# The order of h and y on TensorE in the first stage: whole tiles against half tiles

### What is the reference?

```python
# x: (64, 32, 512)
W = W_sess[session_ids]
b = b_sess[session_ids]
h = jnp.einsum('bct,bch->bht', xm, W) + b[:, :, None]
h = jax.nn.gelu(h, approximate=False)
out = jnp.einsum('bht,hs->bst', h, W2) + b2[None, :, None]
y = out * tmask[:, None, :]
# _L0_ffn_ref on y:
logits = flat @ Wr.T                      # 4 experts, top 2, softmax: gates
mid = jnp.einsum('tf,erf->ter', flat, A)
delta = jnp.sum(gates[:, :, None] * (jnp.einsum('ter,eor->teo', mid, B) * SCALE), axis=1)
x = x + delta
# then x + L1_ffn(L1_cond(x)): products with 512 x 512 matrices and a second routing
```

### What does the change do?

layer_h and layer_y now take the half j as an argument. In one round TensorE does h half 0 of tile t, y half 0 of tile t-1, h half 1 of tile t, y half 1 of tile t-1, and then mid of tile t-2. The gather, the three rest products and the transposes that stood between h and y now stand between h half 1 and y half 1. The matmuls, the banks and the waits of each part are the same; `y_done` is still counted after half 1.

```diff
--- before.py
+++ after.py
@@ -796,19 +796,18 @@
                                   start=(k == 0), stop=(k == 1))
                 last.then_inc(g_done, 1)
 
-            def layer_h(t):
+            def layer_h(t, j):
 
                 pe.wait_ge(xl_ready, t + 1)
                 pe.wait_ge(up_ready, 2 * (t // GT) + 2)
                 pe.wait_ge(low_ready, 2 * (t // GT) + 2)
-                for j in range(2):
-                    if t >= 1:
-                        pe.wait_ge(h_ready, 2 * t + j - 1)
-                    at = (t // GT) % 2, j, t % GT
-                    mm(bank_a[j][:, :], wg_up[:, at[0], at[1], at[2], :, :].rearrange("p b h -> p (b h)"), xg[t % 3][:, j, :],
-                       start=True, stop=False)
-                    mm(bank_a[j][:, :], wg_low[:, at[0], at[1], at[2], :, :].rearrange("p b h -> p (b h)"), xg[t % 3][:, j, :],
-                       start=False, stop=True).then_inc(a_done, 1)
+                if t >= 1:
+                    pe.wait_ge(h_ready, 2 * t + j - 1)
+                at = (t // GT) % 2, j, t % GT
+                mm(bank_a[j][:, :], wg_up[:, at[0], at[1], at[2], :, :].rearrange("p b h -> p (b h)"), xg[t % 3][:, j, :],
+                   start=True, stop=False)
+                mm(bank_a[j][:, :], wg_low[:, at[0], at[1], at[2], :, :].rearrange("p b h -> p (b h)"), xg[t % 3][:, j, :],
+                   start=False, stop=True).then_inc(a_done, 1)
 
             def product_rest(n):
 
@@ -819,20 +818,21 @@
                               kept[:, :], start=True, stop=True)
                 last.then_inc(rest_done, 1)
 
-            def layer_y(t):
-
-                if t >= 3:
-                    pe.wait_ge(ysum_ready, t - 2)
-                elif t == 2:
-                    pe.wait_ge(hbias_saved, 2)
-                else:
-                    pe.wait_ge(rest_saved, t + 1)
-                for j in range(2):
-                    pe.wait_ge(h_ready, 2 * t + j + 1)
-                    for k in range(NC):
-                        last = mm(bank_y[t % 3][:, k * P + j * 2 * C:k * P + (j + 1) * 2 * C],
-                                  hact[:, t % 3, j, k * P:(k + 1) * P], w2_blk, start=True, stop=True)
-                last.then_inc(y_done, 1)
+            def layer_y(t, j):
+
+                if j == 0:
+                    if t >= 3:
+                        pe.wait_ge(ysum_ready, t - 2)
+                    elif t == 2:
+                        pe.wait_ge(hbias_saved, 2)
+                    else:
+                        pe.wait_ge(rest_saved, t + 1)
+                pe.wait_ge(h_ready, 2 * t + j + 1)
+                for k in range(NC):
+                    last = mm(bank_y[t % 3][:, k * P + j * 2 * C:k * P + (j + 1) * 2 * C],
+                              hact[:, t % 3, j, k * P:(k + 1) * P], w2_blk, start=True, stop=True)
+                if j == 1:
+                    last.then_inc(y_done, 1)
 
             def layer_mid(t):
 
@@ -925,7 +925,10 @@
             product_rest(0)
 
             for t in range(NT):
-                layer_h(t)
+                layer_h(t, 0)
+                if t >= 1:
+                    layer_y(t - 1, 0)
+                layer_h(t, 1)
                 if t in GATHER_AT:
                     gather(GATHER_AT[t])
                 if t == 0:
@@ -935,12 +938,13 @@
                 if t == NT - 1:
                     turn_gm(0)
                 if t >= 1:
-                    layer_y(t - 1)
+                    layer_y(t - 1, 1)
                 if t >= 2:
                     layer_mid(t - 2)
                 if t in WB_AT:
                     product_wb(WB_AT[t])
-            layer_y(NT - 1)
+            layer_y(NT - 1, 0)
+            layer_y(NT - 1, 1)
             layer_mid(NT - 2)
             product_m1(0)
             layer_mid(NT - 1)
```

### What does the profiler show before the change?

How to read it: one execution, slowest core, us unless ns; L and a number is a source line. 1 busy time by engine, 2 the same in 40 slices (tenths; PEclk the granted TensorE clock), 3 DMA queues, 4 the chain that set the end, 5 groups by cost and what they waited for, 6 DMA issues and landing times.

```text
span 187.1 us, 3209 instructions
## 1 busy us (share of the span) xinstructions
PE 180.4 (96%) x1164; PEld 167.2 (89%) x1164; DVE 132.2 (71%) x330; ACT 81.9 (44%) x171; POOL 53.0 (28%) x51
## 2 busy tenths in 40 slices
PE   6899999999999979999999999999999999999993
PEld 6779899999989969999888999999999999999992
DVE  2787189987899997333685767777776778775563
ACT  3593599887888473260232322232223211132110
POOL 4323042202435928020132225222341122220000
PEclk9955899999999975699999999999999999999999
DMA  5699973272313206000000320126111111102104
GB/s 132 153 313 297 296 151 101 60 243 96 74 41 110 54 4 228 0 0 4 0 0 0 105 119 5 56 70 270 56 56 56 56 60 60 52 21 99 56 0 168
DMA packets 8094, 17.41 MB, mean 93 GB/s; under 512 B 1032, under 2 KB 1808, under 8 KB 7568
## 3 DMA queue, kind: packets, MB, share of 16 engines
q1 hardware_dynamic: 7488, 16.67, 28.6%
q10 hardware_dynamic: 592, 0.55, 1.1%
HBM read 13.02 MB, written 4.19 MB: 92 GB/s over the span
## 4 chain that ended last, share of the span: by engine, by line
PE 86%; DVE 10%; issue 2%; ACT 1%; POOL 0%; POOLq 0%
PE bank L997 30%; PE bank L833 11%; PE bank L965 7%; PE bank L874 6%; PE bank L845 6%; PE bank L908 4%; PE bank L808 4%; PE bank L810 3%; PE bank L818 3%; DVE xg L511 3%; PE bank L913 2%; PE bank L784 2%; PE bank L795 2%; PE bank L884 1%; DVE ysum L544 1%
## 5 line engine op out<-in xcount | busy, mean ns | idle before, releaser
L833 PEld LDWEIGHTS bank<-small,hact 128*128 128x128 f32 x256 | 33.2, 205 | 1.2
L833 PE MATMUL bank<-small,hact 128*128 128x64 f32 x256 | 32.8, 285 | 0.0
L470 ACT ACTIVATE g<-top 128x1 f32<-128x1 f32 x16 | 4.7, 295 | 55.6 <-DVE top L717 55.6
L382 ACT ACTIVATE hact<-bank,h_bias 128x512 f32<-128x512 f32 x32 | 20.5, 683 | 12.7 <-PE bank L810 12.4
L511 DVE TENSOR_TENSOR xg<-xn,xg 64x1024 fp32r<-64x1024 f32 x16 | 21.7, 1357 | 1.4 <-ACT xg L335 1.0
L997 PE MATMUL bank<-mxh,x1h 128*128 128x392 f32 (+1 forms) x64 | 20.6, 322 | 0.0
L997 PE MATMUL bank<-mxh,wb_h 128*128 128x392 f32 (+1 forms) x64 | 20.5, 321 | 0.0
L997 PE MATMUL bank<-mxl,x1h 128*128 128x392 f32 (+1 forms) x64 | 19.9, 311 | 0.0
L997 PE MATMUL bank<-mxl,wb_h 128*128 128x392 f32 (+1 forms) x64 | 19.9, 311 | 0.0
L997 PE MATMUL bank<-mxh,wb_l 128*128 128x392 f32 (+1 forms) x64 | 19.9, 311 | 0.0
L997 PE MATMUL bank<-mxh,x1l 128*128 128x392 f32 (+1 forms) x64 | 19.9, 310 | 0.0
(11 more groups left out here) (139 smaller groups left out, 385.1 us busy)
## 6 DMA issues: line engine op xcount, KB each, us to landing
xn<-in_x SPq DMA_DIRECT2D x16, 256.0 KB, 3.8
out<-wbase SPq DMA_DIRECT2D x15, 256.0 KB, 2.0
xt<-in_x_t SPq DMA_DIRECT2D x2, 1024.0 KB, 5.2
w_nat<-in_x_t SPq DMA_DIRECT2D x2, 1024.0 KB, 5.0
wbase<-in_W_base SPq DMA_DIRECT2D x4, 256.0 KB, 5.8
w_nat<-in_W SPq DMA_DIRECT2D x4, 256.0 KB, 8.1
xt<-in_dft SPq DMA_DIRECT2D x1, 512.0 KB, 4.5
b_t<-in_B SPq DMA_DIRECT2D x2, 256.0 KB, 6.6
```

Of the source, the lines that this page charges most:

```text
L382: a.activation(hact[:, t % 3, j, :], bank_a[j][:, :], ACT.Gelu, bias=h_bias[:, 2 * t + j:2 * t + j + 1]).then_inc(h_ready, 1)
L833: last = mm(bank_y[t % 3][:, k * P + j * 2 * C:k * P + (j + 1) * 2 * C], hact[:, t % 3, j, k * P:(k + 1) * P], w2_blk, start=True, stop=True)
```

### How long did it take before?

| | |
|---|---|
| median of 3 runs | 189.03 us |
| the profiled execution | 189.22 us, span 187.1 us |
| PE busy | 180.4 us (96%) |
| DVE busy | 132.2 us (71%) |
| ACT busy | 81.9 us (44%) |
| POOL busy | 53.0 us (28%) |
| chain that ended last | PE 86%, DVE 10%, issue 2%, ACT 1% |
| chain by line, first stage | L833 (y) 11%, L845 (mid) 6%, L808 and L810 (h) 4% and 3%, DVE xg L511 3% |

### What was expected?

It took TensorE to bound up to about 48 us, VectorE from 48 to 68 us, then TensorE again. 189.03 us plus 0.6 us for the switches and 0 us for VectorE's chain gave 189.6 us, range 186.4 to 192.0.

### What happened to the run time?

Slower: a run takes 4.4% more time than it did.

The kernel after takes 195.13 us (median of 4, 194.36 to 195.78) against 188.31 us for the kernel before in the same comparison: ratio 1.0443, 95% interval 1.0335 to 1.0552, slower.

The account below looks back on a forecast made before the run.

Parts of the forecast that it names:

- That TensorE bounds up to 48 us and VectorE from 48 to 68 us: First stage: TensorE bounds up to about 48 us, VectorE from 48 to 68 us (11.60 of 12 us busy in its first part).
- One more switch from y to h per tile: TensorE's chain: first matmul of h takes 0.28 instead of 0.23 us, 0.05 us for some 12 tiles, +0.6 us.
- The second GELU half up to 0.7 us later: ScalarE: second GELU half waits, so its copy of xn comes up to 0.7 us later, covered by 1.70 us of slack.
- VectorE's chain unchanged by it: VectorE's stretch: its chain, the one that bounds there, stays as it was despite ScalarE's later copy, 0 us.
- The low stretch kept as it is: TensorE after 68 us, partly at granted clock 0.59: the sum gave no term for a change in this stretch.
- The way to slower: TensorE idles once more and a second stretch like 70 to 80 us runs at 0.59: +4.1 us, 193.7 us.
- The median before as a base: Whole kernel: the sum started from 189.03 us for the kernel before and added its terms to that.

### Why was the prediction wrong?

The main cause: from round 13 on (round t does h of tile t), the new order splits the row of four matmuls of h (512 columns each) that followed an idle time of TensorE, and with the row split TensorE's clock fell to 1.2 GHz for long in every execution. Four traces show it low for 17 us three times and for 30.7 us once, and in none of 22 executions is the mean granted clock above 0.956. With the row whole and nothing added, traces show 10, 17, 17 and 27 us, and 14 of 55 executions of the kernel before have only about 1 us at half speed on record. With the new order in rounds 13 to 15 alone all twelve executions took 193.8 to 199.0 us; with it in rounds 0 to 12 alone, four of eleven took 186.0 to 186.3 us; the kernel before took less than 190 us in 34 of 59, the kernel after in none of ten. With two more matmuls of 512 columns behind h half 0 in those three rounds, which make the row four again, the kernel after fell from 195.6 us to 190.6 us (medians). That the order in rounds 13 to 15 costs the time, and by way of the clock, is shown; that it is the row as such is the reading that fits best, since the two added matmuls restore the row and raise the number of such matmuls as well.

Point by point:

- **That TensorE bounds up to 48 us and VectorE from 48 to 68 us: right.** In the trace after, the chain passes through the same engines in the same order, 2.8 to 3.1 us later, with a round of 3.60 us against 3.61.
- **One more switch from y to h per tile, 0.05 us, +0.6 us in all: mis-sized, it measured nothing.** The first matmul of h does take 0.28 to 0.29 us behind each half of y, but each eight matmuls of y then take 0.84 us, 1.68 for both, where sixteen in a row take 1.73. The round is 3.60 us in the one kernel and 3.61 in the other.
- **The second GELU half up to 0.7 us later, covered by slack: right. VectorE's chain unchanged by it, 0 us: mis-sized, it measured 0.30 us.** From h of round 2 to h of round 13 every trace with the old order took 43.98 to 44.01 us and every one with the new 44.27 to 44.31 us. VectorE did not wait for ScalarE's copy; some of its own instructions took longer and others shorter (one 0.97 us for 0.19, another 0.19 for 1.20). When four added matmuls stand in the idle time of round 12, both orders run at the high clock from 66 us on, and their spans are 182.9 us (new) and 182.8 us (old), so that no larger cost apart from the clock is left.
- **The low stretch kept as it is: this is the step that failed.** The sum took the 10 us at 1.2 GHz of the trace before as a fixed part of the time, and put at nothing, without a reason, what the new order does to its length. The profiled execution after was at 1.2 GHz from 71.8 to 88.8 us, 17.1 us, and 6.8 us more at half speed cost 3.4 us. In the other traces with the new order in rounds 13 to 15 and nothing added it lasted 17.0, 16.9 and 30.7 us.
- **The way to slower, a second low stretch of 10 us for +4.1 us, 193.7 us, at a chance of 0.10: the right kind of event, nearly the right size, and much too small a chance.** It was said to need a new idle time. None was needed: the idle time was there, and the kernel before already stood at the edge, with executions from 184.9 to 201.7 us. One of the three times known beforehand, 193.83 us, lay 4.8 us above their median and hinted at it, and the sum did not ask what it meant.
- **The median before as a base: right in its number, wrong as a fixed point.** Of the difference between the two first traces, 2.8 us had arisen by round 2, mostly ahead of anything the change touches. Other traces of both kernels begin round 2 at 25.6 and 25.8 us, between 24.1 and 26.9, and with the old order in rounds 0 to 12 a trace began round 1 at 22.70 us, as the kernel after did, so this part is scatter and not the order.

One first explanation fell as well: that the old order always ends a low stretch after 10 us. With the old order in rounds 13 to 15 a trace still had 17 us of it, and another trace of the kernel before had 27 us (70.4 to 97.7 us, 198.9 us in all). What the order shifts is how often the clock falls and how long it stays low, not by a fixed length. The Trainium skill ("TensorE: Matmul & The Clock Gate", What's actually happening) says that the gate follows how busy the array was lately, by a monitor that runs freely beside the kernel, so that one kernel warms up at different points from run to run; the traces agree, with lengths of 10, 17, 27 and 31 us, of which those of 10 and 27 us are of one and the same program.

What stays open: why one execution of the same program falls and the next does not; whether the row of four or the number of such matmuls counts; whether the four matmuls put ahead of mid help by ending the idle time or by what they are; and whether the longer idle time of the new order (1.31 for 0.96 us) adds to the risk, for 4 of 11 against 34 of 59 executions is too little to tell. In two traces, one of the kernel before and one with the new order from round 13, the clock fell at 67.9 us, ahead of round 13's first matmul of h, so there the order behind it can have set only the length (10.3 and 30.7 us) and not the fall.

### What carries over to other kernels?

Where the granted clock drops in a profile, its low stretch is part of what a change of order acts on: look for the idle time of TensorE ahead of it and for what runs right behind. Here four matmuls of 512 columns that nothing reads, put into 1.3 us of idle time, gave the kernel after 10 us, while moving half of y ahead of half of h cost 6.5 us (medians) with no engine given more work. Before the effect of such a change is judged, time the unchanged kernel many times: if it scatters by 9% on its own, as here, a single trace shows one draw. What an order costs apart from the clock is read from a stretch that lies at the high clock in every trace: here 43.98 to 44.01 us against 44.27 to 44.31 us, a difference of 0.30 us, where the whole times scatter by 16.8 us.

### What did the hardware show?

- The whole range of one unchanged program, run on one core at a time, was 184.9 to 201.7 us, with groups of times near 185.5, 187.8, 189, 194 and 199 to 201 us.
- Work that computes nothing can shorten a kernel: with four matmuls of 0.23 us added in idle time all ten executions of either order ended at 188.4 us or below, where the highest without them was 201.7 us (old) and 200.6 us (new).
- The same VectorE instruction can take 0.19 or 0.97 us (L570, 128x32 elements) depending on when it runs; shifts of this kind add up to the 0.30 us that the new order costs at the high clock. No run isolates what it shares time with.
- The granted clock of the page can read high where the array runs at half rate: after, the slices from 10 to 24 us read 9, and the windows row of 10 to 24 us reads 1.00, yet a matmul of h takes 0.43 us of the chain there (at 22.70 us) and 0.23 us later. The time per matmul is the surer reading. The Trainium skill ("TensorE: Matmul & The Clock Gate", Seeing it yourself) warns that the clock's records in traces can be unreliable and should be checked against the cost in time; this trace agrees, with 0.43 against 0.23 us. The windows row:

```profile
10.00:24.00 14.00, 14.00 (x50) 12.00 (x50) 7.97 (x14) 7.31 (x14) 3.07 (x2) 1.00 1.05 283
```
